# Closing the first group inside the attention's tail, tanh gates in step 0, and the second group's jobs spread among the units

**Profile.** The page is one execution under the profiler, slowest core; times in us unless marked ns, Lnnn a source line. Parts: engine busy times, 40 slices in busy tenths (PEclk is TensorE's granted clock), DMA queues, the critical chain, the costliest instruction groups (busy, mean ns, idle before and its releaser), DMA issues. The chain is left out here.

```text
span 193.3 us, 4432 instructions; the slowest of 8 cores (191.0 to 193.3 us)
## 1 busy us (share of the span) xinstructions
PE 166.2 (86%) x1503; PEld 148.8 (77%) x1503; DVE 123.8 (64%) x443; ACT 115.4 (60%) x314; POOL 76.4 (40%) x164
## 2 busy tenths in 40 slices
PE   0993988677799899999895999779799999999993
PEld 0993976565777788978774899669598888999991
DVE  4006775294674778796666823786979799955343
ACT  0200318786685587659840699837488778756561
POOL 0022866762501084124132242673736355334231
PEclk9997599999999999999999559999999999999999
DMA  6999993477630369940000000000000000000000
GB/s 173 249 303 285 224 302 117 123 177 157 155 112 3 81 175 280 288 203 3 0 3 0 0 5 0 2 0 3 0 0 0 5 13 0 3 0 10 3 0 21
DMA packets 7272, 16.81 MB, mean 87 GB/s; under 512 B 1746, under 2 KB 3426, under 8 KB 6994
## 3 DMA queue, kind: packets, MB, share of 16 engines
q1 hardware_dynamic: 6290, 14.11, 26.1%
q10 hardware_dynamic: 960, 2.43, 4.3%
HBM read 13.44 MB, written 0.18 MB: 70 GB/s over the span
## 5 line engine op out<-in xcount | busy, mean ns | idle before, releaser
L1207 ACT ACTIVATE e_gate<-ps,k_b 128x181 f32<-128x181 f32 (+3 forms) x120 | 39.1, 379 | 15.9 <-PE ps L1406 14.4
L1406 PE MATMUL ps<-k_n2T,k_Wi 128*128 128x90 f32 (+1 forms) x240 | 43.9, 281 | 0.0
L1406 PEld LDWEIGHTS ps<-k_n2T,k_Wi 128*128 128x128 f32 x240 | 40.2, 205 | 0.2
L1405 PE MATMUL ps<-e_start,k_Wh 128*128 128x181 f32 (+1 forms) x128 | 33.1, 341 | 2.6 <-DVE e_start L1311 2.6
L900 PE MATMUL ps<-f_w_tok,f_shared 128*128 128x128 f32 (+5 forms) x120 | 19.2, 339 | 8.3 <-DMA f_shared<-in_patches 5.3
L900 PEld LDWEIGHTS ps<-f_w_tok,f_shared 128*128 128x128 f32 (+5 forms) x120 | 18.8, 216 | 8.5 <-DMA f_w_tok<-in_tok_W 5.2
L1266 POOL TENSOR_TENSOR e_ig<-e_gate 128x181 f32<-128x181 f32 (+2 forms) x24 | 11.4, 476 | 32.4 <-ACT e_gate L1207 32.4
L1405 PEld LDWEIGHTS ps<-e_start,k_Wh 128*128 128x128 f32 x128 | 19.3, 191 | 5.1 <-DVE e_start L1311 3.4
L656 ACT ACTIVATE f_logits<-f_logits,f_top 120x709 f32<-120x709 f32 x18 | 16.0, 890 | 11.5 <-DVE f_top L834 11.4
L1005 PE MATMUL ps<-f_kS,f_q_hi 128*120 128x512 f32 (+1 forms) x48 | 17.5, 366 | 1.3 <-DVE f_top L834 0.9
L834 DVE CUSTOM_DVE_ANT_0 f_logits<-ps,f_bias 120x709 f32<-120x709 f32 x18 | 15.9, 893 | 3.6 <-issue 3.6
(11 more groups left out here) (155 smaller groups left out, 357.6 us busy)
## 6 DMA issues: line engine op xcount, KB each, us to landing
k_Wi<-in_Wi SPq DMA_DIRECT2D x1, 2048.0 KB, 10.0
k_Wh<-in_Wh SPq DMA_DIRECT2D x1, 2048.0 KB, 16.9
f_bias<-in_bias SPq DMA_DIRECT2D x6, 332.3 KB, 15.5
f_shared<-in_patches ACTq DMA_DIRECT2D x3, 574.0 KB, 10.0
k_Wh<-in_text SPq DMA_DIRECT2D x4, 384.0 KB, 14.2
f_kS<-f_k_hi SPq DMA_DIRECT2D x8, 177.5 KB, 2.8
f_kS<-f_k_lo SPq DMA_DIRECT2D x8, 177.5 KB, 3.0
k_w_mlp<-in_w_mlp SPq DMA_DIRECT2D x2, 256.0 KB, 4.2
```

Source lines behind the costliest of these rows:

```text
L1207: act.activation(gate(u, g), gate_psum(u, g), ACT.Tanh if g == GG else ACT.Sigmoid, bias=keep["b"][:, UNITS[u][1], g:g + 1]).then_inc(S["g ...
L1405: pe.matmul(out, keep["Wh"][:, e, cols], begin(u, H), start=True, stop=False)
L1406: ins = pe.matmul(out[:, 0:x.shape[1]], keep["Wi"][:, e, cols], x, start=st == 0, stop=True)
```

**Starting point.**

| | us |
|---|---|
| median of 3 runs (lowest to highest) | 197.24 (196.97 to 197.44) |
| the profiled execution's own time | 195.39 |
| its span, slowest of 8 cores (191.0 to 193.3) | 193.3 |
| busy: PE, PEld, DVE, ACT, POOL | 166.2, 148.8, 123.8, 115.4, 76.4 |

**Task.**

```python
h = tokens_and_text(x, txt)                                   # [4, 709, 128]
h = h + attention_block(layernorm(h))                         # 8 heads, bias, softmax, w_out,
                                                              # layernorm, mlp with exact gelu, layernorm
x = layernorm(h)
logits = x @ router_w + router_b
top_vals, top_idx = top_k(logits, 2); rw = softmax(top_vals)  # two of 8 experts for each token
# every expert is an LSTM over the 4 sequences as steps; it sees zeros where it wasn't chosen
gates = xt @ Wi + h @ Wh + b                                  # i, f, g, o
c = sigmoid(f) * c + sigmoid(i) * tanh(g)
h = sigmoid(o) * tanh(c)
y = h @ Wo + bo                                               # summed with weights rw
return h_tokens + y
```

**Patch.**

- Group 0's last norm, turn and copy to n2T move from the second block into the first one; its third residual moves from tile 26 to tile 24, with its first half split off (`scale_residual`), which waits for the moments only. GpSimd's `norm_rstd(2)` goes ahead of `normalise(6)`.
- The last pair's reciprocal and normalisation move into the second block. Group 1's projection moves from before unit 0 to after unit 2, group 0's router to after unit 0.
- In step 0 the sigmoid gates become tanh(x/2) on ScalarE, and (t + 1) * 0.5 on GpSimd, for i and for o. The router's shares are also made by tanh, with the rest on VectorE. A dummy gelu at tile 25 loads ScalarE's table.
- The second group's jobs are set 3 to 5 units later at first, 1 to 2 later at the end; the spreading of group 0's masks starts at unit 7 (5 before) and its own job slots close up to the steps that use them.

```diff
 # front block, ACT
+                if n == N + 1:
+                    act.wait_ge(S["eps_ready"], 1)
+                    act.activation(s["unused"][:], s["zero"][0:1, 0:1], ACT.Gelu)
+            copy_out(act, keep, C, ps, LAST)
+            keep_turned(act, keep, C, closing_bank, 0)
 # front block, POOL
+            pool.tensor_scalar(keep["b_half"][:], keep["b"][:], 0.5, None, ALU.mult).then_inc(C["b_half_ready"], 1)
...
-            normalise(pool, 6)
             norm_rstd(pool, c, C, 2, NQ)
+            normalise(pool, keep, C, 6)
 # front block, DVE
                 if n == 23:
                     second_residual(dve, c, C, closing_bank, 0)
-                if n == 26:
+                    scale_residual(dve, keep, c, C, 0)
+                if n == 24:
                     third_residual(dve, keep, c, C, 0)
-            dve.wait_ge(loads["closing"], 16 * 8)
-            normalise(dve, B * GROUPS - 1)
+            third_norm(dve, keep, c, C, 0)
 # front block, PE
+            turn_tokens(pe, keep, C, closing_bank, 0, c["n2"], 2, C["n2_turned"])
+            sums(pe, keep, C, ps, LAST)
 # expert block
-        SPREAD0 = 5
-        WEIGH_LAG = (6, 2, 2, 1)
-        OUTPUT_LAG = (9, 8, 6, 4)
+        SPREAD0 = 6
+        WEIGH_LAG = (8, 2, 2, 1)
+        OUTPUT_LAG = (10, 8, 6, 4)
 # ACT
+                    if UNITS[u][0] == 0 and g != GG:
+                        act.activation(gate(u, g), gate_psum(u, g), ACT.Tanh, bias=keep["b_half"][:, e, g:g + 1], scale=0.5
+                                       ).then_inc(S["gate_read"], 1)
...
-            keep_turned(act, keep, C, bank5, 0)
-            choice_weights(act, c, C, 0)
             for u in range(U):
-                if u == 1:
+                if u == 6:
                     scale_tokens(act, keep, c, C, bank7, 1)
...
                 if u == 2:
-                    keep_routes(act, keep, C, bank6, 0)
+                    choice_weights(act, c, C, 0)
+                if u == 7:
+                    keep_routes(act, keep, C, bank5, 0)
+                    read_spread0(0)
                     gelu(act, keep, c, C, bank7, 1, 0)
                     gelu(act, keep, c, C, bank4, 1, 1)
+                    read_spread0(1)
 # POOL, inputs(u)
                 if st == 0:
+                    pool.tensor_scalar(gate(u, IG), gate(u, IG), 1.0, 0.5, ALU.add, ALU.mult).then_inc(S["i_ready"], 1)
+                    pool.wait_ge(S["i_ready"], u + 1)
                     pool.tensor_tensor(result(u)[1], gate(u, IG), gate(u, GG), ALU.mult).then_inc(S["c0_ready"], 1)
+                    pool.wait_ge(S["gate_read"], gates_before(u) + 3)
+                    pool.tensor_scalar(gate(u, OG), gate(u, OG), 1.0, 0.5, ALU.add, ALU.mult).then_inc(S["o_ready"], 1)
 # DVE
-            third_norm(dve, keep, c, C, 0)
-            first_residual(dve, keep, c, C, bank7, 1)
-            choose_experts(dve, keep, c, C, bank6, 0)
-            first_norm(dve, c, C, 1)
-            lay_out_routes(dve, keep, c, C, 0)
+            invert(dve, keep, C, ps, LAST)
+            normalise(dve, keep, C, LAST)
             for u in range(U + 1):
                 if u >= 1:
                     hidden(u - 1)
+                if u == 1:
+                    choose_experts(dve, keep, c, C, bank5, 0)
+                if u == 2:
+                    lay_out_routes(dve, keep, c, C, 0)
+                if u == 3:
+                    first_residual(dve, keep, c, C, bank7, 1)
+                if u == 4:
+                    weigh_choices(dve, c, C, 0)
                 if u == 5:
+                    first_norm(dve, c, C, 1)
+                if u == 9:
                     second_residual(dve, c, C, bank7, 1)
 # PE
-            project(pe, keep, C, bank7, 1)
-            turn_tokens(pe, keep, C, bank5, 0, c["n2"], 2, C["n2_turned"])
-            route(pe, keep, C, bank6, 0)
+            pe.wait_ge(C["n2T_ready"], 1)
             for u in range(U + OUTPUT_LAG[-1]):
...
+                if u == 0:
+                    route(pe, keep, C, bank5, 0)
+                if u == 2:
+                    pe.wait_ge(C["att_ready"], GROUPS * B)
+                    project(pe, keep, C, bank7, 1)
+                if u == 5:
                     turn_tokens(pe, keep, C, bank7, 1, c["x1n"], 3, C["x_turned"])
-                if u == 2:
-                    turn_routes(pe, keep, c, C, bank6, 0)
+                if u == 6:
+                    turn_routes(pe, keep, c, C, bank5, 0)
+                if u == 7:
+                    spread0(0)
                     mlp_inner(pe, keep, c, C, bank7, 1, 0)
                     mlp_inner(pe, keep, c, C, bank4, 1, 1)
-                if u == 4:
+                    spread0(1)
+                if 2 <= u - SPREAD0 < E:
+                    spread0(u - SPREAD0)
+                if u == 8:
                     mlp_outer(pe, keep, c, C, bank7, 1)
```

More of the change, by code:

```diff
@@ L150, in closing_tensors @@
         "v8": ([NQ, BG, 8], F32), "i8": ([NQ, BG, 8], U32), "if8": ([NQ, BG, 8], F32), "gap": ([NQ, BG], F32),
-        "w2": ([NQ, 2, BG], F32), "chose": ([NQ, 2, B, E], F32), "both": ([NQ, 2, 5, E], F32),
+        "w2": ([NQ, 2, BG], F32), "half": ([NQ, BG], F32), "chose": ([NQ, 2, B, E], F32), "both": ([NQ, 2, 5, E], F32),
         "wk": ([NQ, 2, BG, E], F32), "w": (by_e, F32), "rt": ([NQ, max(RT_PLACES), RT_ROWS], BF16), **norm_tiles(BG),
@@ L158 @@
     y_scaled h1_ready n2_turned n2T_ready route_psum lg_ready tops_ready gap_ready places_ready w2_ready step
-    part_ready rest_ready rt_ready rt_turned routes_ready
+    part_ready rest_ready rt_ready rt_turned routes_ready av_psum oT_ready sum_psum inv_ready o_scaled att_ready
+    b_half_ready shares_ready
 """
@@ L168, in side_by_side, with copy_out, sums, invert @@
     return bank[0:rows, 0:BG * n].rearrange("p (b c) -> p b c", b=BG)
+TURN, AV = 4 * BANK, 6 * BANK
+LAST = B * GROUPS - 1
+def copy_out(act, keep, C, ps, gi):
+    act.wait_ge(C["av_psum"], gi + 1)
+    if gi >= 2:
+        act.wait_ge(C["att_ready"], gi - 1)
+    act.activation(keep["oT"][:, gi % 2, :], ps[:, AV:AV + NQ], ACT.Copy).then_inc(C["oT_ready"], 1)
+def sums(pe, keep, C, ps, gi):
+    pe.wait_ge(C["oT_ready"], gi + 1)
+    pe.matmul(ps[:, AV + P:AV + P + NQ], keep["head_sum"][:], keep["oT"][:, gi % 2, :], start=True, stop=True).then_inc(C["sum_psum"], 1)
+def invert(dve, keep, C, ps, gi):
+    dve.wait_ge(C["sum_psum"], gi + 1)
+    if gi >= 1:
+        dve.wait_ge(C["o_scaled"], gi)
+    dve.reciprocal(keep["inv"][:], ps[:, AV + P:AV + P + NQ]).then_inc(C["inv_ready"], 1)
+def normalise(engine, keep, C, gi):
+    b, g = divmod(gi, GROUPS)
+    o = keep["oT"][:, gi % 2, :]
+    engine.wait_ge(C["inv_ready"], gi + 1)
+    engine.tensor_tensor(o, o, keep["inv"][:], ALU.mult).then_inc(C["o_scaled"], 1)
+    engine.wait_ge(C["o_scaled"], gi + 1)
+    engine.tensor_scalar(keep["att"][:, g, b, :], o, keep["b_v"][:, g:g + 1], None, ALU.add).then_inc(C["att_ready"], 1)
 def project(pe, keep, S, bank, gr):
@@ L289, in second_residual, with scale_residual @@
     norm_stats(dve, c, S, 3 * gr + 1, lambda t: c["r2"][:, t, :], NQ, BG)
-def third_residual(dve, keep, c, S, gr):
+def scale_residual(dve, keep, c, S, gr):
     n = 3 * gr + 1
-    dve.wait_ge(S["rstd_ready"], n + 1)
+    dve.wait_ge(S["moments_ready"], n + 1)
     for i in range(BG):
@@ L299, in third_residual @@
     ins.then_inc(S["y_scaled"], 1)
+def third_residual(dve, keep, c, S, gr):
+    n = 3 * gr + 1
+    dve.wait_ge(S["rstd_ready"], n + 1)
     dve.wait_ge(S["y_scaled"], gr + 1)
@@ L346, in lay_out_routes, with weigh_choices @@
     step(dve, S, gr, 2, ins)
+def weigh_choices(dve, c, S, gr):
+    by_e = [NQ, BG, E]
     chose, both, rt = c["chose"], c["both"], c["rt"]
     dve.wait_ge(S["w2_ready"], gr + 1)
+    dve.tensor_scalar(c["w2"][:, 0, :], c["half"][:], 0.5, 0.5, ALU.mult, ALU.add)
+    dve.tensor_scalar(c["w2"][:, 1, :], c["half"][:], -0.5, 0.5, ALU.mult, ALU.add).then_inc(S["shares_ready"], 1)
+    dve.wait_ge(S["shares_ready"], gr + 1)
     for k in range(2):
@@ L402, in front_phase @@
             q_spread v_psum v_ready padded stacked0 stacked1 bo_step
[L403 removed]
+            s_psum biased exp_done turned turned_act turned_dve
         """, "f_")
@@ L476, in probs_at @@
             return probsT[:, (n // G_TILES) % 2, half * HALF:(half + 1) * HALF, i * ROWS:(i + 1) * ROWS]
-        values_psum, sums_psum = ps[:, AV:AV + NQ], ps[:, AV + P:AV + P + NQ]
+        values_psum = ps[:, AV:AV + NQ]
         def logits_at(n):
@@ L482, in logits_at @@
             return s["logits"][:, i, :] if i < LOGIT_BUFS - 1 else s["w_tok"][0:ROWS, :]
[L484 to L491, removed]
         FULL, EARLY, MIDDLE = slice(0, PCH - 1), slice(0, 2), slice(2, PCH - 1)
@@ L533, in _ @@
             stack_keys(1)
-            sp.dma_start(s["head_sum"][:], d["head_sum"]).then_inc(loads["closing"], 16)
+            sp.dma_start(keep["head_sum"][:], d["head_sum"]).then_inc(loads["closing"], 16)
```

(117 more changed lines are left out.)

16 lines of the change are left out of this document (6 added, 10 removed).

**Effect.** The edit cost 11.9% of the run time.

The changed kernel takes 219.28 us (219.06 to 220.43) against 197.11 us for the kernel before in the same rounds: ratio 1.1186, 95% interval 1.1133 to 1.1239. It is 22 us slower; the forecast was 192.4 us. Ratios and intervals go by the executions in which neither half of the chip was slowed, two of the changed kernel's four, so they are not quotients of the medians given.

A forecast was written before the change was run, and what follows sets the result against it. It took a serial chain from the last head sums to unit 0, then TensorE at clock 0.50, as the bound. 3.2 + 1.3 + 1.0 - 0.7 = 4.8 us; 197.24 - 4.8 = 192.4 us, range 189.0 to 195.8.

The forecast's parts named there:

- The start of unit 0: Between last head sums and unit 0: only copy and block change remain, unit 0 near 104, about 3.2 us gained after tail charge.
- The tail's 0.5 us: In the tail: the third residual now stands ahead of copies that the last values need, charged 0.5 us.
- Table loads, 1.3 us: In step 0: two table loads leave its middle, one stays at its end, about 1.3 us gained.
- GpSimd as the limit of step 0: In step 0: two extra tensor_scalars at 534 ns make units near 1.6 us, 8 units about 13 us against 14.2.
- Projection, masks and gelu, 0.7 us: In units 2 to 8: these jobs crowd in, charged 0.7 us at step 1's start.
- The 1 us that a fuller clock was to give: In step 0: what is left of the full clock's gain after GpSimd eats most of it, about 1 us.
- Steps 2 and 3 run TensorE full, so most is kept: After step 1's start: TensorE is full in steps 2 and 3, so most of the 4.8 us gain lasts.
- The opposite case: Units 7 and 8 and step 2: late masks, routes and closing stall 3 us at each, about 198.4 us; slower 0.09.

**Why the prediction was wrong.**

**The main cause, which the prediction did not have.** In step 1 VectorE's program order decides whether TensorE can run ahead. The change moved VectorE's choice of a start state (a masked copy that TensorE's next unit reads) from two units ahead of its reader to one: `due(u, 1, 2)` became `due(u, 1, 1)` in front of `choose1`. VectorE does the hidden state of unit u-1 and forget and cell of unit u first, which wait for unit u's gates, then the choice for unit u+1, then TensorE may begin unit u+1. Before, that choice was already done, and TensorE computed unit u+1 under the others' work on unit u. With this one number changed in the kernel before and nothing else, the time rose from 196.48 to 215.31 us; with it put back in the changed kernel and nothing else, the time fell from 219.28 to 205.16 us, the ratio to the kernel before from 1.1186 to 1.0436. Step 1 grew from 26.9 to 50.6 us on the slowest cores. About 1.3 us a unit is the lost overlap (in the kernel before with the number changed, one unit took 4.2 us against 2.9, both at full clock). The rest came through the granted clock: with that number alone changed it was 0.68 over step 1 and not 1.00, and at the low clock a unit took 6.1 us. In the changed kernel from 160 to 170 us TensorE's rows show it busy 9.45 of 10 us at a clock of 0.50 (1.2 GHz), with 0.4 to 0.6 us idle in front of each unit:

```profile
160.00:170.00 10.00, 9.45 (x37) 8.74 (x38) 3.14 (x10) 3.75 (x13) 2.56 (x7) 0.50 0.00 0
```

The Trainium skill ("TensorE: Matmul & The Clock Gate", Part 1) says that "the default state is throttled, and activity releases the throttle". The falls behind TensorE's waits agree with it: after the wait of 3.64 us that ended at 133.13 us the clock went from 1.00 to 0.50. But the stretch above, busy 9.45 of 10 us, stayed at 0.50, and step 1 of the kernel before, busy 23.71 of 26.90 us, stayed at 1.00, so a busy row is not enough to read the clock from.

**The start of unit 0.** With group 0's closing out of the path, the prediction put unit 0 near 104 us; it came at 103.53 on the slowest core, 103.3 in the median. From the last head sums to it are 0.78 us, before 4.82. This step held, and in the medians was worth 3.1 us.

**The tail's 0.5 us.** The prediction charged this to the attention's tail for the earlier third residual. It held as far as the traces tell. From the first statistics of the second residual to the last head sums it is 6.9 us (95.89 to 102.75), before 6.4 (96.49 to 102.88).

**Table loads, 1.3 us.** The prediction had them leave the middle of step 0 and counted 1.3 us for it. They left: ScalarE loads a table at 98.91 us for the early gelu, and the next load (1.28 us) comes at 123.07 us with step 1's sigmoid. The Trainium skill ("ScalarE: Activation LUTs", Table sets: the hidden batching unit) advises grouping functions by set. The trace agrees: tanh and gelu in between needed no load. But the 1.3 us never showed. ScalarE was busy 9.6 of 17.1 us in step 0 and not its limit, and in the kernel before TensorE was busy 13.94 of step 0's 14.20 us, and the prediction itself had read it as full from 110 to 112 us, so ScalarE's loads can hardly have set the pace there either.

**GpSimd as the limit of step 0.** The prediction had GpSimd's two new operations a unit set the pace of step 0. Wrong size and wrong limit. The new operation was priced at 534 ns, from a tensor_scalar whose operand is a column; with two constants it takes 280 ns, so the three take 283 + 360 + 280 = 0.92 us a unit where at least 1.42 was forecast. GpSimd's products came 0.9 to 1.3 us apart in the first four units, and it was busy 10.24 of step 0's 17.1 us.

**Projection, masks and gelu, 0.7 us.** This was the prediction's charge for all that crowds into units 2 to 8. The term failed. TensorE's turn of the second group's tokens stands in unit 5, as does VectorE's norm that makes them. Ahead of that norm VectorE worked off the first group's shares and routes (109.71 to 111.98 us) and a hidden state, and so TensorE waited 3.80 us, and the clock fell to 0.50 behind it. Step 0 took 17.1 us where about 13 were forecast, so the 3.1 us won at unit 0 were gone by step 1 (120.4 us, before 120.6). With the choice put back and TensorE's turn of the tokens one unit later, the kernel took 200.60 us and not 205.16; of these 4.6 us about 3 are the turn's own. The 1 us that a fuller clock was to give never came: the clock over step 0 was 0.71, as before.

**"Steps 2 and 3 run TensorE full, so most is kept."** With this the prediction carried its gain at step 1's start over to the end. It is the step that failed worst, as it passes over step 1 altogether: that step was given no change, and it grew by 20.3 us in the medians. The change closes up VectorE's choices in two lines; the prediction priced jobs by their duration and where they stood, and not by what they stand behind. The opposite case it named was 198.4 us, by stalls of 3 us for the first group's masks and routes and of 3 us for the second group's closing. It was not the case that came. With the choice put back (205.16 us) a part of it is found: TensorE waits 0.9 us for the first group's routes, but 3.8, 3.6 and 1.6 us for jobs of the second group.

**What stays open.** With the choice and the tokens' turn mended the kernel still takes 2.0% more than the kernel before. Its step 1 starts 2.4 us earlier and its step 2 5.0 us later (medians 118.2 and 152.5 against 120.6 and 147.5), with TensorE waiting 1.6 us for the second group's n2 and 3.6 us for its routes, and the two units behind the second wait at the low clock (pairs of 0.97 us). Setting the routes' turn a unit later only split that wait (201.15 us). That the whole of the second group's closing stands too late for step 2 fits this, but putting it back was not tried. Nor was any run made without the tanh gates, so what GpSimd's extra operations cost in step 0 is not shown.

**What to carry to other kernels.**

In a software pipeline of several engines that each work off their program in order, as here, a job's slot is a dependency: whatever stands ahead of it in its engine's program must end first, and so must whatever that waits for. Before moving a job, write down what its engine does just ahead of it in the new place, and check that none of that hangs on the unit you want to overlap with. Leave a unit of lead between a producer and its consumer on another engine: here a shared slot cost TensorE waits of 1.6 to 3.8 us, and more through its clock. Moving a consumer later helps only where its own consumer isn't waiting right behind it.

**What the runs showed of the hardware.**

GpSimd's tensor_scalar on 128x91 f32 takes 0.28 us with two constants, less than its tensor_tensor (0.36 us) and half of a tensor_scalar on 128x90 with a column operand (0.53 us).

The clock made the cost of lost overlap more than double, by an estimate from single units: a unit that loses 1.3 us of overlap at full clock loses 3.2 at the low one, since 4.2 us become 6.1. In the changed kernel's step 1 it fell and rose more than once (0.56 in the window from 134 to 138 us, 0.50 to 146, 0.73 to 150, 0.50 from 160 to 170). In the kernel before, four waits of 0.3 to 1.0 us in front of units of step 1 left it at 1.00.
